# A fused eight-core block stack: another order of the steps from the first MoE on, weightings re-divided between two engines, and LayerNorm powers in instructions of two columns

## The edit

The list gets another order from its first entry to its last, with the same steps. Which engine takes a weighting is dealt anew: GpSimd had blocks 0, 1, 4, 9, 11, 13, 14, 15, 17, 18 and 19 and now has 0, 1, 3, 5, 8, 10, 11, 12, 13, 14, 16, 18 and 19, VectorE the others. GpSimd also takes the low part of the keys of half 0 and the normalisation of LayerNorm 10. In every LayerNorm of four tiles, the power that the normalisation waits for is taken by two instructions of two columns each, and the normalisation waits for the second only ahead of its third tile. Here is the diff, with parts of the list left out.

```diff
--- before.py
+++ after.py
@@ STEPS @@
-    ('route', 0), ('weigh', 0), ('norm', 7, 'v'), ('gate0', 0), ('up0', 0), ('up0', 1), ('gate0', 1), ('gated0', 0),
-    ('gate0', 2), ('gate0', 3), ('silu0', 0), ('silu0', 1), ('gated0', 1), ('weights', 0), ('ln', 7), ('silu0', 2),
-    ('gated0', 2), ('up0', 2), ('up0', 3), ('silu0', 3), ('gated0', 3), ('route', 1), ('silu0', 4), ('weigh', 1),
-    ('gate0', 4), ('gate0', 5), ('gate0', 6), ('silu0', 5), ('gated0', 4), ('gated0', 5), ('up0', 4), ('up0', 5),
-    ('up0', 6), ('silu0', 6), ('silu0', 7), ('weights', 1), ('silu0', 8), ('rows', 0, 'p'), ('rows', 1, 'p'),
-    ('rows', 2, 'v'), ('gated0', 6), ('gate0', 7), ('up0', 7), ('gated0', 7), ('up0', 8), ('down0', 0),
-    ('rows', 3, 'v'), ('gated0', 8), ('gate0', 8), ('rows', 4, 'p'), ('down0', 1), ('gate0', 9), ('gate0', 10),
...
-    ('rows', 9, 'p'), ('down0', 7), ('silu0', 10), ('down0', 8), ('down0', 9), ('gated0', 10), ('gate0', 12),
-    ('up0', 11), ('silu0', 11), ('add', 0), ('silu0', 12), ('rows', 10, 'v'), ('moments', 8), ('norm', 8, 'v'),
...
-    ('qt', 0, 1), ('gate0', 16), ('up0', 15), ('silu0', 16), ('gated0', 15), ('low', 0, 'v'), ('up0', 16),
-    ('down0', 13), ('gate0', 17), ('gated0', 16), ('rows', 15, 'p'), ('silu0', 17), ('rows', 16, 'v'),
...
+    ('gate0', 0), ('route', 0), ('weigh', 0), ('norm', 7, 'v'), ('up0', 0), ('gate0', 1), ('gated0', 0),
+    ('gate0', 2), ('up0', 1), ('silu0', 0), ('silu0', 1), ('gated0', 1), ('weights', 0), ('ln', 7), ('silu0', 2),
+    ('gated0', 2), ('gated0', 3), ('up0', 2), ('up0', 3), ('gate0', 3), ('silu0', 3), ('route', 1), ('silu0', 4),
+    ('weigh', 1), ('gate0', 4), ('gate0', 5), ('gate0', 6), ('up0', 4), ('up0', 5), ('gate0', 7), ('silu0', 5),
+    ('gated0', 4), ('gated0', 5), ('up0', 6), ('silu0', 6), ('gated0', 6), ('rows', 0, 'p'), ('rows', 1, 'p'),
+    ('rows', 2, 'v'), ('down0', 0), ('rows', 3, 'p'), ('up0', 7), ('silu0', 7), ('weights', 1), ('silu0', 8),
+    ('up0', 8), ('gated0', 7), ('gated0', 8), ('gate0', 8), ('rows', 4, 'v'), ('down0', 1), ('gate0', 9),
...
+    ('rows', 8, 'p'), ('gated0', 10), ('rows', 9, 'v'), ('silu0', 10), ('gate0', 11), ('down0', 8), ('down0', 9),
+    ('up0', 11), ('gate0', 12), ('silu0', 11), ('rows', 10, 'p'), ('add', 0), ('up0', 12), ('own', 0), ('silu0', 12),
+    ('moments', 8), ('gated0', 11), ('norm', 8, 'v'), ('silu0', 13), ('up0', 13), ('down0', 10), ('gate0', 13),
...
+    ('low', 0, 'p'), ('q', 0), ('down0', 12), ('rotate', 0, 'v'), ('kf', 0), ('kr', 0), ('join', 0, 'v'), ('v', 0),
+    ('kl', 0), ('qt', 0, 0), ('qt', 0, 1), ('qt', 0, 2), ('gate0', 16), ('gated0', 15), ('down0', 13), ('up0', 15),
+    ('gated0', 16), ('rows', 15, 'v'), ('up0', 16), ('place', 0, 0), ('rows', 16, 'p'), ('gated0', 17),
...
-    ('fill', 0, 1), ('rows', 19, 'p'), ('down0', 18), ('down0', 19), ('add', 1), ('moments', 9), ('score', 0),
-    ('score', 1), ('max', 0, 3, 0, 0), ('own', 1), ('max', 0, 3, 1, 0), ('norm', 9, 'v'), ('score', 2), ('score', 3),
-    ('fill', 0, 2), ('score', 4), ('ln', 9), ('max', 0, 3, 2, 0), ('max', 0, 3, 3, 0), ('neg', 0, 3), ('kf', 1),
-    ('kr', 1), ('join', 1, 'v'), ('score', 5), ('q', 1), ('v', 1), ('rotate', 1, 'v'), ('kl', 1), ('low', 1, 'v'),
...
-    ('score', 23), ('score', 24), ('score', 25), ('score', 26), ('pv', (19, 20, 21)), ('moments', 10),
-    ('pv', (22, 23, 24)), ('fill', 1, 3), ('norm', 10, 'v'), ('score', 27), ('score', 28), ('score', 29),
...
+    ('fill', 0, 1), ('down0', 17), ('down0', 18), ('down0', 19), ('add', 1), ('moments', 9), ('score', 0),
+    ('max', 0, 3, 0, 0), ('max', 0, 3, 1, 0), ('score', 1), ('score', 2), ('score', 3), ('fill', 0, 2), ('score', 4),
+    ('norm', 9, 'v'), ('ln', 9), ('own', 1), ('score', 5), ('max', 0, 3, 2, 0), ('max', 0, 3, 3, 0), ('kf', 1),
+    ('kr', 1), ('neg', 0, 3), ('join', 1, 'v'), ('q', 1), ('v', 1), ('rotate', 1, 'v'), ('kl', 1), ('low', 1, 'v'),
...
+    ('score', 23), ('score', 24), ('score', 25), ('pv', (19, 20, 21)), ('moments', 10), ('fill', 1, 3),
+    ('norm', 10, 'p'), ('score', 26), ('score', 27), ('score', 28), ('pv', (22, 23, 24)), ('score', 29),
...
-    ('pv', (34, 35)), ('yraw', 1), ('weigh', 2), ('silu', 0, 0), ('gate', 0, 1), ('silu', 0, 1), ('yout', 1),
-    ('up', 0, 0), ('up', 0, 1), ('gated', 0, 0), ('final', 1), ('gate', 0, 2), ('put', 0, 0), ('silu', 0, 2),
-    ('hm', 0, 0), ('project', 1), ('moments', 11), ('gated', 0, 1), ('turn', 0, 0), ('norm', 11, 'v'),
...
+    ('pv', (34, 35)), ('weigh', 2), ('yraw', 1), ('silu', 0, 0), ('gate', 0, 1), ('silu', 0, 1), ('yout', 1),
+    ('up', 0, 0), ('final', 1), ('up', 0, 1), ('gated', 0, 0), ('silu', 0, 2), ('hm', 0, 0), ('project', 1),
+    ('gate', 0, 2), ('moments', 11), ('gated', 0, 1), ('gated', 0, 2), ('norm', 11, 'v'), ('hm', 0, 1), ('up', 0, 2),
...
@@ -193,6 +193,11 @@
 
     eng = NORMS.get(L, "v")
     return eng, sum(len(tiles_of(l)) for l in range(L) if NORMS.get(l, "v") == eng) + a + 1
+
+
+def powers(L, a):
+
+    return sum(-(-len(tiles_of(l)) // 2) for l in range(L)) + a // 2 + 1
 
 
 def cols_of(L):
@@ -412,11 +417,12 @@
 
         def normalise(eng, L):
             r = L % 2
-            eng.wait_ge(rstd_ready, L + 1)
             eng.wait_ge(stats_ready, L + 1)
             if L >= 2:
                 eng.wait_ge(ln_t, L - 1)
             for a, t in enumerate(tiles_of(L)):
+                if a % 2 == 0:
+                    eng.wait_ge(rstd_ready, powers(L, a))
                 eng.tensor_scalar(hn[:, r, a, :], rows_of(L)[:, t, :], mv[:, r, a, 0:1],
                                   rs[:, r, 1 if L // 2 in FFNS else 0, a:a + 1], ALU.subtract, ALU.mult)\
                     .then_inc(normalised(L, a)[0], 1)
@@ -564,16 +570,17 @@
 
                 r, p = L % 2, L // 2
                 n = slice(0, len(tiles_of(L)))
+                pairs = [slice(a, min(a + 2, n.stop)) for a in range(0, n.stop, 2)]
                 pool.wait_ge(stats_ready, L + 1)
                 mu, var = mv[:, r, n, 0], mv[:, r, n, 1]
                 scale = rs[:, r, :, n]
                 if p in FFNS:
                     link(pool.tensor_scalar(rtmp[:, r, 1, n], var, 1.0 + EPS, EPS * EPS, ALU.mult, ALU.add))
-                    pool.tensor_tensor(scale[:, 1], rtmp[:, r, 1, n], nhalf[:, 1, n], ALU.pow).then_inc(rstd_ready, 1)
+                    for a in pairs:
+                        pool.tensor_tensor(rs[:, r, 1, a], rtmp[:, r, 1, a], nhalf[:, 1, a], ALU.pow).then_inc(rstd_ready, 1)
                 link(pool.tensor_scalar(rtmp[:, r, 0, n], var, EPS, None, ALU.add))
-                ins = pool.tensor_tensor(scale[:, 0], rtmp[:, r, 0, n], nhalf[:, 0, n], ALU.pow)
                 if p in FFNS:
-                    link(ins)
+                    link(pool.tensor_tensor(scale[:, 0], rtmp[:, r, 0, n], nhalf[:, 0, n], ALU.pow))
 
                     if p == FFN1:
                         pool.wait_ge(ub_ready, L % 2 + 1)
@@ -581,7 +588,8 @@
                     link(pool.tensor_tensor(shift[:, r, n], scale[:, 0], mu, ALU.mult))
                     pool.tensor_scalar(own[:, r, 1, n], shift[:, r, n], -0.5, None, ALU.mult).then_inc(own_ready, 1)
                 else:
-                    ins.then_inc(rstd_ready, 1)
+                    for a in pairs:
+                        pool.tensor_tensor(rs[:, r, 0, a], rtmp[:, r, 0, a], nhalf[:, 0, a], ALU.pow).then_inc(rstd_ready, 1)
 
             def taps():
```

More of the change, by code:

```diff
@@ L100 @@
 STEPS = [
[18 rows of a table removed]
-    ('place', 0, 3), ('max', 0, 0, 0, 0), ('down0', 15), ('silu0', 18), ('max', 0, 0, 1, 0), ('max', 0, 0, 2, 0),
-    ('max', 0, 0, 3, 0), ('gate0', 18), ('up0', 18), ('down0', 16), ('rows', 17, 'p'), ('neg', 0, 0), ('gated0', 18),
[18 rows of a table added]
+    ('max', 0, 0, 0, 0), ('max', 0, 0, 1, 0), ('silu0', 18), ('max', 0, 0, 2, 0), ('down0', 15), ('max', 0, 0, 3, 0),
+    ('place', 0, 3), ('gate0', 18), ('up0', 18), ('down0', 16), ('rows', 17, 'v'), ('neg', 0, 0), ('gated0', 18),
     ('max', 0, 1, 0, 0), ('max', 0, 1, 1, 0), ('qt', 0, 3), ('fill', 0, 0), ('max', 0, 1, 2, 0), ('max', 0, 1, 3, 0),
@@ L122 @@
     ('neg', 0, 1), ('gated0', 19), ('rows', 18, 'p'), ('max', 0, 2, 0, 0), ('gate0', 19), ('max', 0, 2, 1, 0),
-    ('up0', 19), ('max', 0, 2, 2, 0), ('max', 0, 2, 3, 0), ('neg', 0, 2), ('silu0', 19), ('down0', 17),
-    ('fill', 0, 1), ('rows', 19, 'p'), ('down0', 18), ('down0', 19), ('add', 1), ('moments', 9), ('score', 0),
-    ('score', 1), ('max', 0, 3, 0, 0), ('own', 1), ('max', 0, 3, 1, 0), ('norm', 9, 'v'), ('score', 2), ('score', 3),
-    ('fill', 0, 2), ('score', 4), ('ln', 9), ('max', 0, 3, 2, 0), ('max', 0, 3, 3, 0), ('neg', 0, 3), ('kf', 1),
@@ L142 @@
-    ('pv', (22, 23, 24)), ('fill', 1, 3), ('norm', 10, 'v'), ('score', 27), ('score', 28), ('score', 29),
-    ('score', 30), ('ln', 10), ('score', 31), ('pv', (25, 26, 27)), ('pv', (28, 29, 30)), ('score', 32),
-    ('score', 33), ('score', 34), ('route', 2), ('score', 35), ('gate', 0, 0), ('pv', (31, 32, 33)),
```

(35 more changed lines are left out.)

## What the kernel has to compute

```python
x = L0_attn_x                                            # (2, 1024, 128), f32
x = x + 0.5 * ffn0(ln(x))      # LayerNorm, silu(h @ w1 + b1) @ w2 + b2, residual halved
x = x + linear_attn(ln(x))     # elu + 1 features, k-v state, 3-tap convolution, projection
x = x + 0.5 * ffn0(ln(x))
x = x + 0.5 * moe(ln(x))       # 16 experts of width 64, top 2, and one shared expert of width 256
x = x + causal_attn(ln(x))     # 16 heads of 8, rotary positions, softmax
x = x + 0.5 * moe(ln(x))
# moe: cw = top-2 weights of the router; out = sum_e cw_e * (silu(x@Wg_e) * (x@Wu_e)) @ Wd_e + gated shared expert
```

## Baseline

| what | value |
|---|---|
| time, median of 3 runs | 202.07 us (201.83 to 202.49) |
| the profiled execution's own time | 201.86 us |
| its span, on the slowest core (core 1) | 200.1 us |
| spans of the 8 cores | 198.2 to 200.1 us |
| granted TensorE clock, mean | 1.000 (core 1: 0.991) |
| TensorE busy | 185.9 us, 93% of the span |
| VectorE busy | 125.9 us, 63% |
| ScalarE busy | 106.5 us, 53% |
| GpSimd busy | 58.4 us, 29% |

### Profiler output for the unedited kernel

The page is one execution under the profiler, slowest core; times in us unless marked ns, Lnnn a source line. Parts: engine busy times, 40 slices in busy tenths (PEclk is TensorE's granted clock), DMA queues, the critical chain, the costliest instruction groups (busy, mean ns, idle before and its releaser), DMA issues.

```text
span 200.1 us, 4158 instructions; the slowest of 8 cores (198.2 to 200.1 us)
## 1 busy us (share of the span) xinstructions
PE 185.9 (93%) x1432; PEld 145.1 (72%) x1432; DVE 125.9 (63%) x423; ACT 106.5 (53%) x236; POOL 58.4 (29%) x92
## 2 busy tenths in 40 slices
PE   7999998799899899999999999998978989999795
PEld 2557897597488777779989888875745566677594
DVE  2373566363733699438277748996778899228572
ACT  2088663843395133503114494674697775985241
POOL 3857635073895020430227032420000000100100
PEclk9999999979999999999999999999999999999999
DMA  5599400000000001893990000000000000000001
GB/s 117 154 276 301 178 2 2 2 3 0 0 3 0 0 0 51 149 243 96 179 229 18 0 0 3 3 0 0 3 0 3 0 3 2 3 5 0 0 0 29
DMA packets 4638, 10.30 MB, mean 51 GB/s; under 512 B 613, under 2 KB 999, under 8 KB 4490
## 3 DMA queue, kind: packets, MB, share of 16 engines
q1 hardware_dynamic: 4432, 9.96, 19.8%
q10 hardware_dynamic: 186, 0.08, 0.2%
HBM read 9.84 MB, written 0.20 MB: 50 GB/s over the span
## 4 chain that ended last, share of the span: by engine, by line
PE 58%; DVE 7%; ACT 4%; issue 4%; POOL 1%; POOLq 0%; DVEq 0%; ACTq 0%
PE bank L1364 9%; PE bank L1470 5%; PE bank L1156 5%; PE bank L1480 4%; PE bank L1157 4%; PE bank L1160 4%; PE bank L1410 4%; PE bank L1223 3%; ACT qz L817 2%; PE bank L1390 2%; PE bank L1151 2%; PE bank L1164 2%; PE bank L1165 1%; PE bank L1168 1%; PE bank L1183 1%
## 5 line engine op out<-in xcount | busy, mean ns | idle before, releaser
L785 ACT ACTIVATE sg<-bank 128x512 f32<-128x512 f32 (+1 forms) x26 | 14.5, 577 | 25.9 <-PE bank L1160 16.3
L456 POOL TENSOR_TENSOR hbuf<-pool,gb 128x512 f32<-128x512 f32 x11 | 15.3, 1395 | 37.2 <-DVE pool L1034 27.8
L573 POOL TENSOR_SCALAR rtmp<-mv 128x4 f32<-128x4 f32 (+1 forms) x12 | 3.5, 293 | 70.9 <-DVE mv L884 70.6
L826 ACT ACTIVATE pool<-bank 128x512 f32<-128x512 f32 x36 | 19.8, 599 | 6.2 <-PE bank L1483 3.9
L1066 DVE CUSTOM_DVE_ANT_0 masked<-bank,consts_f 128x512 bf16<-128x512 f32 x32 | 21.1, 684 | 1.5 <-PE bank L1470 1.2
L1364 PEld LDWEIGHTS bank<-dw,hbuf 128*128 128x128 f32 x160 | 20.0, 191 | 1.4 <-POOL hbuf L456 0.2
L1364 PE MATMUL bank<-dw,hbuf 128*128 128x128 f32 x160 | 20.3, 276 | 0.0
L817 ACT ACTIVATE qz<-bank 32x128 fp32r<-32x128 f32 x64 | 17.1, 267 | 6.0 <-PE bank L1464 4.7
L1034 DVE TENSOR_TENSOR pool<-sg,bank 128x512 f32<-128x512 f32 (+1 forms) x26 | 16.8, 663 | 5.1 <-ACT sg L785 3.5
L1470 PE MATMUL bank<-kt,qz 128*128 128x512 f32 x48 | 17.8, 441 | 0.8 <-issue 0.7
L420 DVE TENSOR_SCALAR hn<-x,mv,rs 128x128 f32<-128x128 f32 x40 | 12.0, 384 | 9.6 <-POOL rs L574 5.9
(11 more groups left out here) (217 smaller groups left out, 429.7 us busy)
## 6 DMA issues: line engine op xcount, KB each, us to landing
gb<-cw_rows SPq DMA_DIRECT2D x8, 384.0 KB, 8.8
tables<-table_in SPq DMA_DIRECT2D x1, 1024.0 KB, 13.5
gb<-cw_rows SPq DMA_DIRECT2D x4, 256.0 KB, 4.2
gb<-gw_in SPq DMA_DIRECT2D x1, 640.0 KB, 7.4
gb<-uw_in SPq DMA_DIRECT2D x1, 640.0 KB, 8.8
dw<-dw_in SPq DMA_DIRECT2D x1, 640.0 KB, 11.7
x<-x_in SPq DMA_DIRECT2D x2, 256.0 KB, 4.2
pool<-q_in SPq DMA_DIRECT2D x2, 256.0 KB, 4.7
```

The source lines that it names most:

```text
L456: eng.tensor_tensor(hbuf[:, m % HB, :], su[:, su_of(m), :], gb[:, rows_at(m), :], ALU.mult)\
L785: act.activation(sg[:, m % 2, 0:w], gate_bank(m)[:, 0:w], ACT.Silu).then_inc(sg_ready, 1)
L826: act.activation(pb[:, n % PB, :], bank_of(s), ACT.Exp, scale=SCALE).then_inc(p_ready, 1)
```

## Expected

TensorE was taken to bound the kernel from the first MoE on, with GpSimd's power in the chain at earlier LayerNorms. Powers 0.8, first MoE -0.3, causal part +0.2: 0.7 us gained, so 201.4 us, range 200.0 to 202.8.

## Timing with the edit

The kernel now needs 1.0% less time.

The changed kernel takes 199.99 us (199.63 to 200.67, four runs) against 202.07 us before: a ratio of 0.990, with a 95% interval from 0.987 to 0.993, so 2.1 us or 1% faster. Its profiled execution took 200.07 us, with a span of 198.4 us on its slowest core, core 5. The middle core of the eight tells the same: its span went from 198.9 to 196.7 us.

The account below looks back on a forecast made before the run.

Parts of the forecast that it names:

- The causal part: Order of the list in the causal attention: 0.2 us gained, given as a guess.
- The powers: Two-column powers at LayerNorms: first tile 0.31 us sooner; 0.3 us second FFN, 0.2 linear attention, 0.3 MoE, sum 0.8.
- LayerNorm 9: Last half of the MoE: 0.3 us gained from the power, with own(1) also out of the way of ScalarE's copy.
- The term for the last tile: LayerNorms of four tiles: second power ends at 1.44 us, ahead of the third tile's turn, so all tiles gain 0.31 us.
- The first MoE: New order there: TensorE idles some 0.6 us, a gap of 0.36 us closes, net 0.3 us lost; first down product sooner.
- The way to the other side: Later second weight transposes delay broadcasts and GpSimd's weightings, down products wait a microsecond or more: 203.2 us; slower given 0.18.

## Looking back

### Why the prediction was right in its direction, and which step missed

The prediction was 201.4 us, with 200.0 as the low end and 0.47 for faster; 199.99 was measured, at the very low end of the range (0.01 us beneath it) and three times the gain that was forecast. The direction came out by luck: the two terms that were worked out, powers and first MoE, were to gain 0.5 us and come to a loss of 0.5 to 0.9 us as measured, and the gain came from a term that was called a guess. The main cause of the gain is the new order of the causal attention's part of the list. With that part alone in the kernel before, the time fell by 1.1% (ratio 0.989, 0.984 to 0.994), and from the update behind the first MoE to the end 2.1 us were saved. The other parts nearly cancel: powers -0.5 in the linear attention and +0.3 in the second FFN, with at most 0.2 to 0.4 more at the start, whose own scatter is 0.7; first MoE +1.0 alone and +1.5 in the whole change; last MoE -0.6 in the whole and -0.9 alone.

- **The causal part: "I can only guess: 0.2 us gained". This step failed.** It was worth 2.1 us, and the last MoE, which the sum left out, another 0.6. The profile of before had the sign of it: between 131 and 175 us TensorE waited 4.0 us in nine places, 2.5 of them for ScalarE (after: 2.1 and 0.6), in a kernel that was taken for bound by TensorE. Each engine takes its entries in the list's order, so a step that is ready waits behind one that isn't needed yet. ScalarE's four copies of a block (1.13 us) stood where the work behind them was urgent. With one block alone put ahead of a product with the values, into a gap of ScalarE, the kernel saved 0.64 us; with another alone put behind two exponentials, 0.35 us. The late entries of that part alone (from the second tile's maxima on) saved 0.62 us. Perfetto Trace Analysis, a page of the Trainium skill, says under Per-engine timelines that ScalarE, VectorE and GpSimd are strict FIFO (first in, first out); the traces here agree, as the exponentials behind the moved block started 0.6 us sooner though nothing of them had changed.
- **The powers: each normalised tile 0.31 us sooner, the last of the four too, for 0.8 us in all with LayerNorm 9 below.** The length of a two-column power was right (0.72 forecast, 0.72 to 0.76 measured), and so was the first tile's gain, roughly (0.2 us). The term for the last tile was mis-sized. It took 0.36 us for each normalisation, the duration of a record, but four of them follow each other in 1.11 us, so the third tile used to start some 0.5 us behind the first, at about 1.55 us from the power's start, and the second power ends at 1.5 us. Four tiles were done 2.16 us after the power's start before and 2.11 us after. What remained is 0.5 us in the linear attention, where half 1's first tile came 0.2 us sooner and its four normalisations took 1.45 us instead of 1.78, which was not forecast; and 0.3 us were lost in the second FFN, where GpSimd's own chain of powers (1.48 us for two of them against 1.03 for one) makes half 1 wait. With the powers alone the ratio was 0.999 (0.995 to 1.004), and the middle core's span 0.5 us shorter.
- **LayerNorm 9: 0.3 us "at the last half of the MoE, where own(1) also leaves the way of ScalarE's copy".** With the causal part alone ScalarE's copy came 5.34 us behind the update, against 5.40 before. The copy of own(1) did move behind it, but ScalarE then stood idle for 0.60 us ahead of the copy until TensorE had done the transposes; this term was 0.1 us at most.
- **The first MoE: "net 0.3 us lost".** The direction and the wait were right: TensorE idles 0.70 us ahead of the weights' transposes, where 0.6 was forecast, and the gap of 0.36 us closed. But two waits were missed: 0.4 to 0.5 us for a silu that the list puts later on ScalarE, and the first down product. It was said to come 1 us sooner, with its weighting ready. It could come 1.5 us sooner (16.9 us behind the update instead of 18.4), and that is ahead of the weighting on four of the eight cores; on the slowest core TensorE waited 1.48 us for it, because the filler matmuls ended at 83.7 us and the weighting only at 85.2, behind a late load of the router's weights. With this part alone the middle core lost 1.0 us and the kernel was 0.9% slower (ratio 1.009, 1.006 to 1.012).
- **The way to the other side, 203.2 us by late weightings,** came in part. Its wait of a microsecond or more is there at the first down product: 0.60 to 1.48 us on four cores of the whole change. The larger gain behind it covered it. With the MoE's part alone the kernel did take 203.6 us; there the first weighting was late on two cores, by 0.24 and 0.63 us, and the rest were the waits just named. It was the load ahead of the first weighting that came late, though, and not the second transposes of the weights.

The MoE's part costs 0.5 us more on the middle core of the whole change than alone (64.88 against 64.41 us) because of that load: where the weighting was in time both take 64.4 us, and the load was late on four cores of the one and on two of the other, in one profiled execution each. What stays open is why it lands late on one core and not on another, which entries of the last MoE's part gain, and what gains in the rest of the causal part: the two single moves account for 1.0 of its 2.1 us.

### What to carry to other kernels

When every engine walks one list, cut the new list where both orders have done the same steps and time the parts alone: here one part gave 2.1 us of gain and another took 1 us back. A step brought forward can also overtake a load whose landing scatters, so look at all cores and not at one: here the first down product, 1.5 us sooner, waited up to 1.48 us on four cores of eight. Price an order by the waits of the stretch it touches, and not by the busy share of the whole: a stretch where the bounding engine shows several short waits for an engine that copies or evaluates is where an order can gain, by moving what is not urgent behind what is, or into that engine's gaps. And when an instruction is split so that the next engine may start sooner, compare the second part's end with the time at which the third tile really used to start, by the spacing of the consumers and not by their durations, and ask who else queues on the engine that now works longer.

### What the runs showed of the hardware

In nine of the ten profiled executions one or more cores lose 1.7 us in the linear attention, whatever the kernel (in that of the kernel with the powers alone none did). TensorE's granted clock then stands at half, which is the lower of its two levels (1.2 GHz instead of 2.4), for some 3.4 us from about 39 us on (an estimate from the means, 0.66 over the 4 us shown below and 0.82 over the next 2). Busy time by stretches in the kernel before: core 0 first, then core 1; the number behind the engines is the granted clock:

```profile
38.00:42.00 4.00, 3.01 (x21) 2.77 (x22) 2.40 (x8) 3.97 (x6) 0.40 (x1) 1.00 0.02 6
```

```profile
38.00:42.00 4.00, 3.43 (x15) 3.25 (x16) 1.96 (x7) 3.97 (x5) 0.82 (x1) 0.66 0.01 4
```

From VectorE's update of half 1 in the first FFN to that of half 0 behind the linear attention it is 20.33 us on the cores at full clock and 22.00 us on this one. Up to the fall TensorE did the same on all eight cores: from 10 to 12 us behind the update of half 1 in the first FFN it was busy for 1.34 us of 2.00, and in the next 1.0 us for 0.5. In the kernel before it was one core of eight that lost its clock, in the kernel with the block of the row maxima ahead of the product four. As the metric is the slowest core, it often takes this loss, and differences of half a microsecond between kernels are seen sooner on the middle core. What brings the clock down on one core and not on another was not tried.

The power of -1/2 on GpSimd took 0.57 us for one column, 0.72 to 0.76 for two and 1.03 for four, over 128 partitions; an estimate from a line through the first and the last is that about 0.42 us of it is there whatever the columns. One normalisation of a single tile of 128 columns took 0.81 us on GpSimd, 0.35 us on VectorE. In half 1 of the linear attention, VectorE's four normalisations took 1.78 us before, one of them 1.20 us long, while GpSimd filled memory beside them, and 1.44 us in the kernel with the powers alone; in most other places of the kernel before four took 1.11 us, and 1.26 us in half 0 of the same stage. What held up the long one was not tried.
